# Moving two rotation passes of the queries behind the norm maxima, one copy ahead of a normalisation, and two weight loads to an earlier tile

## The chip, the cores and the metric

One Trainium2 chip, 8 cores, no communication between them. The time is the device time of the slowest core in microseconds (us). Each core has TensorE (matmuls), VectorE, ScalarE, GpSimd and SyncE; the last two issue the transfers here. The profile calls them PE (PEld its weight loads), DVE, ACT, POOL and SP.

## The reference

A pre-norm layer on x of [4, 2048, 2048]: attention with 16 query heads of 128 columns in 4 groups that share keys and values, and a gated feed-forward part with 8-bit weights.

```python
x = x + attn(layernorm(x));  x = x + ffn(layernorm(x))
q, k, v = x @ w_aq[g, h], x @ w_ak[g], x @ w_av[g];  q, k = rope(q), rope(k)
s = q @ k.T * 128 ** -0.5, causal;  r = sum over heads of softmax(s) @ v @ w_ao[g, h]
ffn = down(silu(gate(x)) * up(x)),  with W = (wq - 128) * scale
```

rope splits a head's 128 columns in halves: even * cos - odd * sin, and even * sin + odd * cos.

## The kernel before

**Work per core.** Two cores share a sequence. Each holds all 16 tiles of 128 rows of it, own tiles first, computes keys and values for all of them, and queries, attention output and feed-forward for its 8 own tiles (1024 rows). The order on each engine is written out by hand; counters (semaphores) tie the engines together, and each engine and each DMA queue takes its instructions in order.

**Stage A** (`stage_a`, lines 38 to 57, called once per engine with that engine's steps). `T(t)` transposes normalised tile t, `K(c, g)` makes the keys of group g for four tiles, `V(t)` the values of tile t, `Q(n)` a query half. The order is T(0) to T(3), then K(0,0), T(4), K(0,1), T(5), K(0,2), T(6), K(0,3), T(7), then K(1,0), T(8), V(0), K(1,1), T(9), V(1) and so on, and Q(0) and Q(1) between the last V.
- SyncE loads the x tiles (`x_load`, line 205). There are six places; `x_place` says which tile goes where. Tile 6 is the second fill of place 0, tile 7 the second fill of place 1, so `x_in[0] >= 32` means tile 6 has landed and `x_in[1] >= 32` tile 7.
- GpSimd loads key weights (lines 256, 259), then the four value weights `wv[0..3]` (line 262, 1 MB of float32 each, cast to bfloat16 on the way), then the first query weights once all tiles are normalised.
- VectorE: `norm_x(t)` takes the statistics of a tile (line 666), `rope_k` rotates keys, `max_k` takes the maximum of the keys' squared norms.
- ScalarE: `apply_x(t)` normalises tile t (line 567) when VectorE's statistics are there; `evict_xt(t)` copies the transposed tile from PSUM (line 574, two copies) and then calls `apply_x` for a later tile. `keys` of group 0 waits for the copies of tile 3 (`t_ev >= 8`, line 324). `values(0)` waits for each of the four value weights before its quarter (line 343).

**Attention** runs over 192 units, 12 for each head h (`U = 12 h + u`). Half 0 of the query rows has units 0 to 3, half 1 has units 4 to 11. In a unit's turn TensorE computes `scores(U)` (line 392), then `weighted(U - 2)` (414 values; 422 or 425 the sums, in bank 6), then a block of the next head's query projection (line 363, bank 7, in units 0 to 7), and in units 9 and 10 `norms_q` (line 377) for the even and the odd half of the next head's queries, also in bank 7. Scores of a unit wait for the exponential two units back. ScalarE computes the exponentials (line 626), copies a finished query half (`copy_q`, line 600, in units 4 and 8), and after units 3 and 11 inverts the sums (lines 635, 637). VectorE masks or sums each unit's probabilities (785, 791), scales the output (`evict_o`, 797), and for the next head's queries has for each half `part_q(0..3)`: three passes (693, 695, 698) that read the copy `qraw` and write t1, t2, and a sum (703) that writes `qT`. `max_q` (754) takes the maximum of the norms of a half out of bank 7; the odd half's norms wait for the even half's maximum. After the odd maximum ScalarE computes a bound and `bias_q` (766) the bias of the next head's exponentials, which unit 0 of that head waits for. The scores of units 0 to 3 read the even half of `qT`, those of unit 4 wait for the odd half. GpSimd squares the copies (line 272) and issues the query and output weights.

The odd half of the next head is b = 2h + 3. Before the change VectorE does `part_q(0, b)` in unit 8, `part_q(1, b)` and `part_q(2, b)` in unit 9, `part_q(3, b)` in unit 10, each behind that unit's mask, and `max_q` in units 10 and 11 ahead of the mask.

**Behind attention**: output projection (460), second norm and transposes (475), gate and up (492), down (523). The change touches none of it.

Of the kernel before, what the change touches and what calls it, by code (L numbers as in the profile page):

```python
# [14 lines left out]
NT = 16  # L15
OWN = 8
MCN = 16
HEADS = 16
# [15 lines left out]
def sems(nc, *names):  # L34
    return [nc.alloc_semaphore(n) for n in names]
# [32 lines left out]
def unit(U):  # L68

    h, u = U // NH, U % NH  # L70
    half, kp = ORDER[u]
    return h, u, half, kp, max(0, 128 * (kp - 4 * half))
# [9 lines left out]
def build():  # L82
# [84 lines left out]
    def bankb(b):  # L167
        return psb[:, b * 1024:(b + 1) * 1024]
# [3 lines left out]
    x_in = sems(nc, *(f"x_in{i}" for i in range(6)))  # L172
# [81 lines left out]
    def gpsimd(q):  # L254
        q.wait_ge(x_in[1], 16)
        q.dma_start(wk[0].ap(), dwk[0]).then_inc(wk_in[0], 16)
        q.wait_ge(x_in[3], 16)
        for g in range(1, G):
            q.dma_start(wk[g].ap(), dwk[g]).then_inc(wk_in[g], 16)
        q.wait_ge(x_in[1], 32)  # L260
        for i in range(4):
            q.dma_start(wv[i].ap(), dwv[i]).then_inc(wv_in[i], 16)
        q.wait_ge(xln_done, NT)
        for h in range(3):
            q.dma_start(wq[h].ap(), dwq[h]).then_inc(wq_in[h], 16)
        q.wait_ge(n2k_mm, 4 * G)
        for h in range(HEADS):
            for n in (2 * h, 2 * h + 1):
                q.wait_ge(qcp_done, n + 1)
                if h:  # L270
                    q.wait_ge(n2q_mm, n - 1)
                q.tensor_tensor(sqq[n % 2].ap(), qraw[n % 2].ap(), qraw[n % 2].ap(),  # L272
                                ALU.mult).then_inc(sqq_done, 1)
            q.wait_ge(q_mm, 2 * h + 2)
            if h + 3 < HEADS:
                q.dma_start(wq[h % 3].ap(), dwq[h + 3]).then_inc(wq_in[h % 3], 16)
            if h == 0:
                q.wait_ge(v_mm, NT)
                q.wait_ge(k_mm, 4 * G)
            if h < 12:  # L280
                q.dma_start(wo[h].ap(), dwo[h]).then_inc(wo_in0, 16)
        for h in range(12, HEADS):
            q.dma_start(wo[h].ap(), dwo[h]).then_inc(wo_in1, 16)
        for i in range(2 * HCN):
            if i == 4:
                q.wait_ge(o_done, 2 * HEADS)
                q.wait_ge(xln_done, NT)
            if i >= 8:
                q.wait_ge((g_mm, u_mm)[i % 2], (i - 8) // 2 + 1)
            q.dma_start(wt[i % 8].ap(), dwgu[i]).then_inc(wt_in[i % 8], 16)  # L290
        q.wait_ge(r_done, 4 * OWN)
        for i in range(4 * NGRP):
            if i >= 5:
                j = i - 5
                if j % NGRP >= NGRP - 2:
                    q.wait_ge(dt_mm, (j // NGRP + 1) * OWN)
                else:
                    q.wait_ge(d_mm, (j // NGRP) * (NGRP - 2) + j % NGRP + 1)
            q.dma_start(wd[i % 5].ap(), dwd[i]).then_inc(wd_in[i % 5], 16)
# [246 lines left out]
    def scalar(s):  # L546
# [15 lines left out]
        def apply_x(t):  # L562
            scale_and_offset(t, bn_step, rs_step)
            if t >= 3:
                s.wait_ge(t_mm, 2 * (t - 2))
            r = rst.ap()[:, (t % 3) * 4:(t % 3) * 4 + 4]
            s.activation(xln[t % 3].ap(), xst[x_place(t)[0]].ap(), AF.Identity, bias=r[:, 2:3],
                         scale=r[:, 1:2]).then_inc(xln_done, 1)

        def evict_xt(t):  # L570
            c, j = t // 4, t % 4
            for i in range(2):
                s.wait_ge(t_mm, 2 * t + i + 1)
                s.copy(bass.AP(xlT[c], 8 * i * 512 + j * 128,  # L574
                               [[MCN * 512, 128], [512, 8], [1, 128]]),
                       bankb(i)).then_inc(t_ev, 1)
            if t < 3:
                apply_x(t + 2)
            elif 4 <= t < NT - 1:
                apply_x(t + 1)  # L580

        def square_k(c, g):
# [32 lines left out]
        for U in range(NU + 2):  # L615
            h, u, half, kp, c0 = unit(U)
# [45 lines left out]
    def vector(v):  # L662
# [25 lines left out]
        def rope_part(k, src, c, col, step, n):  # L688

            cs, sn = cosT[c // 2].ap(), sinT[c // 2].ap()  # L690
            if k == 0:
                v.wait_ge(step, 4 * n)
                v.tensor_tensor(t1.ap(), src, cs[:, col:col + 512], ALU.mult).then_inc(step, 1)
            elif k == 1:
                v.tensor_tensor(t2.ap()[0:64, :], src[64:128, :], sn[64:128, col:col + 512],  # L695
                                ALU.mult).then_inc(step, 1)
            else:
                v.tensor_tensor(t2.ap()[64:128, :], src[0:64, :], sn[0:64, col:col + 512],  # L698
                                ALU.mult).then_inc(step, 1)

        def rope_add(dst, step, n):
            v.wait_ge(step, 4 * n + 3)
            v.tensor_tensor(dst, t1.ap(), t2.ap(), ALU.add).then_inc(step, 1)
# [36 lines left out]
        def part_q(k, n):  # L740
            if k == 0:
                v.wait_ge(qcp_done, n + 1)
                if n == 0:
                    v.wait_ge(kr_step, 64)
            if k < 3:
                rope_part(k, qraw[n % 2].ap(), n % 2, (n % 2) * 512, qr_step, n)
            else:
                rope_add(qT[(n // 2) % 2].ap()[:, (n % 2) * 512:(n % 2 + 1) * 512], qr_step, n)

        def max_q(n):  # L750
            h = n // 2
            v.wait_ge(n2q_mm, n + 1)
            qm = qmx.ap()[:, (h % 2) * 8:(h % 2) * 8 + 8]
            v.tensor_reduce(qm[:, n % 2:n % 2 + 1], bank(7), AX.X, ALU.max).then_inc(qmax_done, 1)  # L754
            if n % 2 == 0:
                return
            if h == 0:
                v.wait_ge(k2_step, 2)
            v.wait_ge(qmax_done, n + 1)
            g = h // 4  # L760
            v.tensor_scalar(qm[:, 2:4], qm[:, 0:2], k2s.ap()[:, 4 + g:5 + g], 1e-18,
                            ALU.mult, ALU.max).then_inc(qpr_done, 1)

        def bias_q(h):
            v.wait_ge(qb_step, 2 * h + 2)
            v.tensor_scalar(nbq.ap()[:, 2 * (h % 2):2 * (h % 2) + 2],
                            qmx.ap()[:, (h % 2) * 8 + 6:(h % 2) * 8 + 8], -1.0, OFF,
                            ALU.mult, ALU.add).then_inc(nbq_done, 1)
# [10 lines left out]
        def mask_or_sum(U):  # L779
            h, u, half, kp, c0 = unit(U)  # L780
            both = PT[U % 4].ap().rearrange("p (j q) -> p j q", j=2)
            if half == 0 or kp >= 4:
                diag = both[:, :, c0:c0 + 128]
                v.wait_ge(exp_done, U + 1)
                v.tensor_tensor(diag, diag, mask.ap().rearrange("p (j q) -> p j q", j=2),  # L785
                                ALU.mult).then_inc(mask_done, 1)
            else:
                v.wait_ge(exp_done, U + 1)
                if U >= 8:
                    v.wait_ge(pvz_mm, U - 3)  # L790
                v.tensor_tensor(psm[kp % 2].ap(), both[:, 0, :], both[:, 1, :],
                                ALU.add).then_inc(psm_done, 1)
# [7 lines left out]
        for U in range(NU + 2):  # L800
            h, u = U // NH, U % NH
            if h + 1 < HEADS and u in (10, 11):
                max_q(2 * h + 2 + (u == 11))
            if U < NU:
                mask_or_sum(U)
            if U >= 2 and (U - 2) % NH in (3, 11):
                evict_o(2 * ((U - 2) // NH) + ((U - 2) % NH == 11))
            if h + 1 < HEADS:
                a, b = 2 * h + 2, 2 * h + 3
                if u == 4:  # L810
                    part_q(0, a)
                    part_q(1, a)
                elif u == 5:
                    part_q(2, a)
                elif u == 6:
                    part_q(3, a)
                elif u == 8:
                    part_q(0, b)
                elif u == 9:
                    part_q(1, b)  # L820
                    part_q(2, b)
                elif u == 10:
                    part_q(3, b)
                elif u == 11:
                    bias_q(h + 1)

        def dequantize(i):
            v.wait_ge(wt_in[i % 8], 16 * (i // 8 + 1))
            v.tensor_scalar(wt[i % 8].ap(), wt[i % 8].ap(), -128.0, None,  # L829
                            ALU.add).then_inc(deq_done, 1)  # L830
# [148 lines left out]
```

## Time and profile before

| | |
|---|---|
| median of 3 runs | 1561.3 us (1560.12 to 1563.65) |
| profiled execution | 1565.94 us; span of its slowest core (5) 1564.3 us |
| spans of the 8 cores | 1550.5 to 1564.3 us, mean granted clock 0.990 to 0.997 |
| TensorE busy, core 5 | 1474.0 us, 94% |
| VectorE, ScalarE, GpSimd busy | 524.2, 411.5, 125.1 us |

How to read it: times are counted from the span's start on one core. A busy share says what an engine did, not whether the end depends on it; a wait of the engine that bounds a stage does. In the first 80 us TensorE is busy 35.8 us and the 16 transfer engines 98%; from 190 to 520 us, the attention, TensorE is busy 292 of 330 us; behind 520 us it hardly stops.

### The profile page before, as it was taken

To read this page: it belongs to the slowest core of one execution; us is meant where nothing else is said; L and a number is where in the kernel's file an instruction comes from. 1 tells how busy PE (TensorE), PEld (TensorE's weight loads), DVE (VectorE), ACT (ScalarE), POOL (GpSimd) and SP (SyncE) were. 2 spreads that over 40 slices of the span, in tenths; PEclk is the share of its full clock that TensorE was granted. 3 is DMA by queue.
4 is the path that set the end of the run, shared out by engine and by line. 5 is a ranking of instruction groups with operands and counts; after the bars stand their busy time and mean duration, and the time that the engine had idled before them with its cause. 6 is when DMAs were issued, how large, how long until landed. Compare 5 with 4: busy or idle time off the path is not lost.

```text
span 1564.3 us, 19685 instructions; the slowest of 8 cores (1550.5 to 1564.3 us)
## 1 busy us (share of the span) xinstructions
PE 1474.0 (94%) x7280; PEld 691.1 (44%) x7280; DVE 524.2 (34%) x915; ACT 411.5 (26%) x542; POOL 125.1 (8%) x208
## 2 busy tenths in 40 slices
PE   1799988898888999999999999999999999999998
PEld 1344444444444444444444444444444444444443
DVE  3865455555556334211111111111111113131313
ACT  5764266676666332300000000000000000000000
POOL 0000011111111000000000000000001000000000
PEclk9999999999999999999999999999999999999999
DMA  9922132223202953554444444454446135767662
GB/s 248 262 87 41 27 55 54 37 47 55 55 14 31 206 178 125 154 89 76 73 81 76 73 81 75 74 81 74 75 81 100 22 63 126 133 132 126 128 128 67
DMA packets 40123, 145.09 MB, mean 93 GB/s; under 512 B 4960, under 2 KB 5088, under 8 KB 35808
## 3 DMA queue, kind: packets, MB, share of 16 engines
q0 software_dynamic: 24768, 90.19, 34.8%
q1 hardware_dynamic: 15264, 53.66, 10.8%
q8 instruction: 61, 1.00, 0.3%
q14 instruction: 30, 0.25, 0.1%
HBM read 217.23 MB, written 16.78 MB: 150 GB/s over the span
## 4 chain that ended last, share of the span: by engine, by line
PE 88%; DMA 4%; DVE 3%; ACT 2%; issue 2%; SPq 0%; DVEq 0%; POOL 0%; ACTq 0%; POOLq 0%
PE ps L492 39%; PE ps L523 20%; PE ps L460 7%; PE ps L363 7%; PE ps L344 3%; PE ps L414 3%; PE ps L392 3%; PE ps L329 3%; DMA a_xst<-x_kv 2%; PE ps L425 2%; DMA a_wv<-w_v 2%; ACT a_PT L626 2%; DVE s_qmx L754 1%; DVE a_t L698 1%; DVE a_t L695 1%
## 5 line engine op out<-in xcount | busy, mean ns | idle before, releaser
L492 PE MATMUL ps<-c_x2T,d_wt 128*128 128x512 bf16 x2816 | 608.1, 379 | 1.7 <-ACT c_x2T L650 1.7
L492 PEld LDWEIGHTS ps<-c_x2T,d_wt 128*128 128x128 bf16 x2816 | 275.5, 98 | 333.9 <-issue 1.9
L523 PE MATMUL ps<-e_wd,d_gu 128*128 128x512 bf16 x1408 | 308.1, 383 | 1.6 <-DVE d_gu L859 1.6
L859 DVE SCALAR_TENSOR_TENSOR d_gu<-ps,s_sut,d_gsil 128x1024 bf16<-128x1024 f32 x44 | 56.5, 1284 | 502.8 <-PE ps L492 502.8
L523 PEld LDWEIGHTS ps<-e_wd,d_gu 128*128 128x128 bf16 x1408 | 138.7, 99 | 171.0 <-issue 15.0
L659 ACT ACTIVATE d_gsil<-ps,s_sgt 128x1024 f32<-128x1024 f32 x44 | 49.0, 1114 | 545.2 <-PE ps L492 545.2
L626 ACT ACTIVATE a_PT<-ps,s_nbq 128x1024 bf16<-128x1024 f32 x192 | 169.6, 901 | 81.3 <-PE ps L392 70.3
L363 PE MATMUL ps<-a_xlT,a_wq 128*128 128x512 bf16 x512 | 131.5, 382 | 0.5 <-DVE s_qmx L754 0.5
L460 PE MATMUL ps<-a_wo,a_oT 128*128 128x512 bf16 x512 | 114.9, 386 | 0.0
L290 POOL DMA_DIRECT2D d_wt<-w_gu x88 | 46.9, 536 | 648.7 <-PE ps L492 621.8
L852 DVE TENSOR_SCALAR e_wd<-e_wd 128x2048 bf16<-128x2048 bf16 x44 | 30.2, 692 | 200.5 <-DMA e_wd<-w_d 200.5
L392 PE MATMUL ps<-a_qT,a_KT 128*128 128x512 bf16 (+3 forms) x384 | 94.6, 328 | 2.5 <-ACT a_PT L626 2.5
L414 PE MATMUL ps<-a_PT,a_VT 128*128 128x512 bf16 (+3 forms) x384 | 94.6, 328 | 0.5 <-DVE a_PT L785 0.5
L460 PEld LDWEIGHTS ps<-a_wo,a_oT 128*128 128x128 bf16 x512 | 50.5, 99 | 61.0 <-issue 9.7
L329 PE MATMUL ps<-a_xlT,a_wk 128*128 128x512 bf16 x256 | 61.0, 394 | 11.3 <-ACT a_xlT L574 9.4
L363 PEld LDWEIGHTS ps<-a_xlT,a_wq 128*128 128x128 bf16 x512 | 48.1, 98 | 51.5 <-issue 6.3
L344 PE MATMUL ps<-a_wv,a_xlT 128*128 128x512 bf16 x256 | 58.9, 383 | 5.8 <-DMA a_wv<-w_v 5.8
L272 POOL TENSOR_TENSOR a_sqq<-a_qraw 128x512 bf16<-128x512 f32 x32 | 33.2, 1037 | 311.7 <-ACT a_qraw L600 311.7
L785 DVE TENSOR_TENSOR a_PT<-a_PT,s_mask 128x256 bf16<-128x256 bf16 x128 | 37.2, 291 | 58.5 <-ACT a_PT L626 56.7
L829 DVE TENSOR_SCALAR d_wt<-d_wt 128x2048 bf16<-128x2048 bf16 x88 | 56.6, 685 | 0.0
L425 PE MATMUL ps<-a_PT,s_ones 128*128 128x512 bf16 (+3 forms) x256 | 55.8, 300 | 0.0
L392 PEld LDWEIGHTS ps<-a_qT,a_KT 128*128 128x128 bf16 x384 | 36.1, 98 | 44.3 <-issue 8.6
(66 smaller groups left out, 826.4 us busy)
## 6 DMA issues: line engine op xcount, KB each, us to landing
d_wt<-w_gu POOLq DMA_DIRECT2D x88, 512.0 KB, 5.2
e_wd<-w_d POOLq DMA_DIRECT2D x44, 512.0 KB, 5.3
a_xst<-x_kv SPq DMA_DIRECT2D x16, 1024.0 KB, 14.1
a_wq<-w_q POOLq DMA_DIRECT2D x16, 512.0 KB, 5.3
a_wo<-w_o POOLq DMA_DIRECT2D x16, 512.0 KB, 7.3
c_xo<-x_kv SPq DMA_DIRECT2D x8, 1024.0 KB, 7.6
r_buf<-c_rt SPq DMA_DIRECT2D x8, 1024.0 KB, 4.7
e_rsl<-r_buf SPq DMA_DIRECT2D x32, 256.0 KB, 7.2
```

What stands on the lines that cost most here:

```text
L329: mm = e.matmul(bank(2 + i % 2), wk[g].ap()[:, mc * 128:(mc + 1) * 128], xlT[c].ap()[:, mc * 512:(mc + 1) * 512], start=(mc == 0), stop=(m ...
L344: mm = e.matmul(bank(4 + t % 2), xlT[c].ap()[:, mc * 512 + j * 128:mc * 512 + (j + 1) * 128], wv[mc // 4].ap()[:, (mc % 4) * 512:(mc % 4 + ...
L363: mm = e.matmul(bank(7), wq[h % 3].ap()[:, mc * 128:(mc + 1) * 128], xlT[c].ap()[:, mc * 512:(mc + 1) * 512], start=(mc == 0), stop=(mc == ...
L392: mm = e.matmul(bank(2 * (U % 2) + j)[:, c0:512], KT.ap()[:, g * T + j * 1024 + kp * 128: g * T + j * 1024 + (kp + 1) * 128], qT[h % 2].ap ...
L414: e.matmul(bank(4 + half)[:, c0:512], VT.ap()[:, (8 * j + kp) * 512 + g * 128:(8 * j + kp) * 512 + (g + 1) * 128], PT[U % 4].ap()[:, j * 5 ...
L425: mm = e.matmul(bank(6)[:, c0:512], ones.ap(), PT[U % 4].ap()[:, j * 512 + c0:(j + 1) * 512], start=(first and j == 0), stop=(last and j = ...
L460: mm = e.matmul(bank(n % 6), oT.ap()[:, h * 1024 + k * 128:h * 1024 + (k + 1) * 128], wo[h].ap()[:, p * 512:(p + 1) * 512], start=(h == 0) ...
L492: mm = e.matmul(bank(b0 + p), wt[(2 * hc + w) % 8].ap()[:, mc * 128:(mc + 1) * 128], x2T.ap()[:, mc * 1024 + p * 512:mc * 1024 + (p + 1) * ...
L523: return e.matmul(bank(t), guT[hc].ap()[:, t * 128:(t + 1) * 128], wd[i % 5].ap()[:, hh * 512:(hh + 1) * 512], start=(hc == 0), stop=(hc = ...
L626: s.activation(PT[U % 4].ap().rearrange("p (j q) -> p j q", j=2)[:, :, c0:512], bank(2 * (U % 2), 2).rearrange("p (j q) -> p j q", j=2)[:, ...
L829: v.tensor_scalar(wt[i % 8].ap(), wt[i % 8].ap(), -128.0, None, ALU.add).then_inc(deq_done, 1)
L859: v.scalar_tensor_tensor(guT[hc].ap(), bank(6 if hc % 2 else 2, 2), sut.ap()[:, hc:hc + 1], gsil[hc % 2].ap(), ALU.mult, ALU.mult).then_in ...
```

## The change

Three edits, each a change of order or of one wait; no instruction is added or removed.

1. `gpsimd`: loads `wv[0]` and `wv[1]` wait for x tile 6, `wv[2]` and `wv[3]` for x tile 7; before, all four waited for tile 7.
2. `evict_xt` on ScalarE: `apply_x(4)` is called after the copies of tile 3 and no longer after those of tile 2.
3. VectorE in attention: of the odd query half, pass 1 stands in unit 11 ahead of `bias_q`, pass 2 in unit 0 and the sum in unit 1 of the head that uses them; pass 0 stays in unit 8. In units 9 and 10 nothing of the rotation is left.

```diff
-        q.wait_ge(x_in[1], 32)
         for i in range(4):
+            q.wait_ge(x_in[i // 2], 32)
             q.dma_start(wv[i].ap(), dwv[i]).then_inc(wv_in[i], 16)
...
-            if t < 3:
+            if t < 2:
                 apply_x(t + 2)
-            elif 4 <= t < NT - 1:
+            elif 3 <= t < NT - 1:
                 apply_x(t + 1)
...
                 elif u == 8:
                     part_q(0, b)
-                elif u == 9:
+                elif u == 11:
                     part_q(1, b)
-                    part_q(2, b)
-                elif u == 10:
-                    part_q(3, b)
-                elif u == 11:
                     bias_q(h + 1)
+            if u < 2 and 1 <= h < HEADS:
+                part_q(2 + u, 2 * h + 1)
```

## Rows read from the trace of the kernel before

**Rows 1.** Waits of PE on core 5: total us, times, longest us.
```profile
PE ps L377 <- DVE s_qmx L754: 34.8, 15, 2.3
...
PE ps L329 <- ACT a_xlT L574: 9.4, 1, 9.4
...
PE ps L344 <- DMA a_wv<-w_v: 5.8, 2, 4.9
```

**Rows 2.** Timeline, a head's end: start us, us, instruction [idle before <-releaser].
```profile
247.34 0.69 DVE L695 TENSOR_TENSOR a_t<-a_qraw,a_sin 64x512 f32<-64x512 f32 x1
248.06 0.69 DVE L698 TENSOR_TENSOR a_t<-a_qraw,a_sin 64x512 f32<-64x512 f32 x1
248.77 0.69 DVE L754 TENSOR_REDUCE s_qmx<-ps 128x1 f32<-128x512 f32 x1
...
249.61 0.38 PE L377 MATMUL ps<-a_sqq,s_ones 128*128 128x512 bf16 x1 [2.32 <-DVE s_qmx L754]
...
251.79 0.29 DVE L785 TENSOR_TENSOR a_PT<-a_PT,s_mask 128x256 bf16<-128x256 bf16 x1 [0.45 <-ACT a_PT L626]
...
252.18 0.17 DVE L766 TENSOR_SCALAR s_nbq<-s_qmx 128x2 f32<-128x2 f32 x1
252.50 1.48 ACT L626 ACTIVATE a_PT<-ps,s_nbq 128x1024 bf16<-128x1024 f32 x2 [0.42 <-DVE s_nbq L766]
```

**Rows 3.** Timeline, the start of the head that ends in rows 2.
```profile
231.78 1.48 ACT L626 ACTIVATE a_PT<-ps,s_nbq 128x1024 bf16<-128x1024 f32 x2 [0.42 <-DVE s_nbq L766]
...
233.42 0.60 ACT L635 ACTIVATE a_lnz<-ps 128x512 f32<-128x512 f32 x1 [0.16 <-PE ps L425]
...
234.18 0.49 PE L392 MATMUL ps<-a_qT,a_KT 128*128 128x384 bf16 x2
...
234.84 0.69 DVE L797 TENSOR_TENSOR a_oT<-ps,a_lnz 128x512 bf16<-128x512 f32 x1 [1.19 <-ACT a_lnz L637]
234.94 0.59 PE L425 MATMUL ps<-a_PT,s_ones 128*128 128x512 bf16 x2
...
237.32 0.59 PE L392 MATMUL ps<-a_qT,a_KT 128*128 128x512 bf16 x2
```

**Rows 4.** Timeline of the first 90 us.
```profile
29.59 1.93 PE L309 MATMUL ps<-s_ident,a_xln 128*128 128x128 bf16 x16 [3.00 <-ACT a_xlT L574]
...
38.85 1.90 ACT L574 COPY a_xlT<-ps 128x1024 bf16<-128x1024 bf16 x2
...
40.90 5.00 PE L329 MATMUL ps<-a_xlT,a_wk 128*128 128x512 bf16 x16 [9.38 <-ACT a_xlT L574]
...
62.72 2.46 DVE L666 BATCH_NORM_STATS2 s_bn<-a_xst 128x6 f32<-128x512 f32 x4
...
71.39 1.89 PE L344 MATMUL ps<-a_wv,a_xlT 128*128 128x512 bf16 x8
...
80.06 1.86 PE L344 MATMUL ps<-a_wv,a_xlT 128*128 128x512 bf16 x4 [4.90 <-DMA a_wv<-w_v]
```

**Rows 5.** Line 262, the four value loads.
```profile
L262 POOL DMA_DIRECT2D a_wv<-w_v x4: 532/552/567, 49.2 to 50.7; - x4
...
DMA to landing us min/median/max: 12.9/20.9/29.2
```

**Rows 6.** The chain that ended last: start us, us, the landing of x tile 7.
```profile
18.82 29.83 DMA a_xst<-x_kv
```

**Rows 7.** Line 205 in the window 8 to 16 us: x tile 6.
```profile
L205 SPq DMA_DIRECT2D a_xst<-x_kv x1: 328/328/328, 14.7 to 14.7; - x1
...
DMA to landing us min/median/max: 30.0/30.0/30.0
```

**Rows 8.** Timeline, the last head, unit 2.
```profile
505.90 0.48 PE L392 MATMUL ps<-a_qT,a_KT 128*128 128x384 bf16 x2 [0.51 <-ACT a_PT L626]
```

**Rows 9.** Timeline of the first query half: GpSimd's squaring and VectorE's pass 0.
```profile
175.91 1.03 POOL L272 TENSOR_TENSOR a_sqq<-a_qraw 128x512 bf16<-128x512 f32 x1 [41.09 <-ACT a_qraw L600]
176.00 1.49 DVE L693 TENSOR_TENSOR a_t<-a_qraw,a_cos 128x512 f32<-128x512 f32 x1 [3.02 <-ACT a_qraw L600]
```

## Prediction

> **What bounds the kernel now.** I read the list of waits of the tensor engine first. The reader is to see there that three of its lines belong to what the diff touches: 34.8 us in 15 waits of line 377 for the maxima of line 754, 9.4 us of line 329 for the copies of line 574, 5.8 us of line 344 for the value weights [rows 1]. The rest of attention and the feed-forward stages run with the tensor engine busy and are untouched. Then I read the timeline of one head's end and of the next head's start [rows 2, 3], because 15 equal waits of 2.3 us are one pattern repeated, and last the timeline and the landings of the first 80 us [rows 4 to 7]. All rows are from core 5, the slowest. Letters used below: a head has units 0 to 11; its odd query half needs four VectorE steps, pass 0, 1, 2 (lines 693, 695, 698) and the sum (line 703).
>
> **Part 1, the rotation passes.** TensorE cannot start the norms of the odd half (line 377) before the maximum of the even half (line 754) has read the one PSUM bank both use. That maximum stands on VectorE behind pass 1 and pass 2: they start at 247.34 and 248.06, the maximum at 248.77, and TensorE goes on at 249.61 after 2.32 us idle [rows 2]. The norms of the even half were in the bank long before: all of TensorE's wait is VectorE's queue. The change takes both passes out. The maximum then starts at 247.34, 1.43 us earlier, and TensorE at 248.18. The wait shrinks from 2.3 to 0.9; it does not vanish, because the maximum itself (0.69) and the mask of unit 9 ahead of it stay. 15 heads x 1.43 = **21.5 us**.
>
> What is late next. No step is dropped; three are moved, and none issues a DMA. I carry every row of the head's start into the next head with the old period, 252.50 - 231.78 = 20.72, less 1.43, so plus 19.29 [rows 2, 3].
> - Pass 1 now stands at unit 11 ahead of the bias (line 766). The mask of unit 11 moves to 250.36 and ends at 250.65, pass 1 (0.72 with its gap) ends at 251.37, the bias at 251.57, and the exponential of unit 0 starts at 251.72, where the plain shift gives 251.07: 0.65 us late. The pair of exponentials (1.48) ends at 253.20. TensorE's scores of unit 2 need the first of them and stand at 234.18 + 19.29 = 253.47: hidden, with 0.3 us or more to spare.
> - Behind that pair ScalarE takes the logarithm of the sums (line 635, 0.60), now 253.25 to 253.85. TensorE's line 425, which reuses bank 6, stands at 254.23: hidden by 0.4.
> - Pass 2 follows the mask of unit 0 and pass 3 (the sum) follows the eviction of line 797 at unit 1. That eviction is 0.5 late, 254.66 to 255.35, and the sum ends at about 256.1. The scores of unit 4 are the first reader of the odd half, at 237.32 + 19.29 = 256.61: hidden by 0.5.
> If any of these covers is gone, its lateness comes straight off the 1.43. I take no loss, and keep up to 0.5 us per head for the range.
>
> The last head has no query blocks between its units, and there TensorE does wait for the exponentials, 0.51 us at unit 2 [rows 8]. So the 0.65 us of the late exponential counts in full, and the sum (0.69) stands ahead of its unit 4: at least 0.65, at most 1.34. I take 1.3, since the chain of that head has no slack at either place. Part 1 nets 21.5 - 1.3 = **20.2 us**.
>
> **Part 2, the value weights.** Today all four loads wait for x tile 7, which lands at 18.82 + 29.83 = 48.65 [rows 6]; GpSimd issues at 49.2, and they land 12.9 to 29.2 us after issue, the last at 79.9 [rows 5]. Line 344 starts at 71.39 and waits for the third and fourth, the fourth until 80.06 [rows 4]. Tile 6 lands 30.0 us after its issue at 14.7, at 44.7 [rows 7]. The first two loads go out 48.65 - 44.7 = 3.95 us earlier. Loads three and four still wait for tile 7, but the queue is in order and one load takes (79.9 - 62.1) / 3 = 5.9 us, so their issue at about 49 is in time and all four move up together: the last to about 75.9. Nothing on GpSimd's queue behind the loads is waiting: the query loads wait for the whole normalisation.
>
> What it costs: the x tiles share the transfer engines. One x tile alone took 3.95 us (44.7 to 48.65), and under both streams a 1 MB weight took 5.9. Four more microseconds of sharing put x tile 8 back by about 4 x (1 - 3.95 / 5.9) x 5.9 / 3.95 = 2 us. Its statistics started at 62.72 without a wait [rows 4], so tile 8 is there by 64.7 at worst, and part 3 below gives TensorE's preceding work a lead; even if line 344 kept its 71.39, its first three quarters need 2.6 us and it would stand waiting at 74.0 for the load at 75.9. So the last value load stays the bound, and TensorE leaves it **4.0 us** earlier. Bounds: nothing, if the load is held back by work ahead of it in the queue; and 5.8 us [rows 1] plus 0.9 if it vanishes: the four matmuls behind the wait took 1.86 us at the low clock, the eight ahead of it 1.89 [rows 4]. I take the lead of tile 6 over tile 7, which is the nearest row.
> The Trainium skill (DMA: Bandwidth & Descriptors, section Queues, rings and completion order) says that each transfer engine takes turns between the queues that have work, packet by packet. By that rule the early weights come at the price of the x tiles, as the 3.95 and 5.9 us here agree.
>
> **Part 3, the fourth tile's copy.** The two copies of tile 3 (line 574) were done at 38.85 because the application of tile 4, whose data landed late, stood ahead of them on ScalarE; the transposes had ended at 31.5 [rows 4]. Now they run at about 30.8 to 32.7, and the keys of group 0 can start near 33 instead of 40.90. Tile 4's application, which ends at 38.9 just ahead of the copies' old place, is not delayed: the copies are done before its data is normalised. VectorE's first key rotation moves up by some 5 us. But everything gained has to pass the value loads of part 2, which are bound by transfers, not by this chain. **Priced at nothing** beyond part 2; what it pays for is the cover used there. If the loads were early, it could show up to 3 us more; a loss is excluded, since nobody waits for what moves back.
>
> **The sum.** 20.2 + 4.0 + 0 = 24.2 us. The profiled execution took 1565.9 us (span 1564.3), so 1541.7 for one like it. It lies 4.6 above the median of the runs shown, 1561.3; the moved waits are the same in each run, so the forecast is 1561.3 - 24.2 = **1537.1 us**.
>
> **Rivals.**
> - The weights do not come earlier, or another core, on which tile 6 leads tile 7 by less, becomes the slowest. For: all transfer engines are loaded in this stretch. Against: GpSimd did stand idle for tile 7. Only part 1 is left: 1561.3 - 20.2 = 1541.1. Chance 0.20.
> - The wait moves to the head's start: one of the covers of 0.3 to 0.5 us does not hold, and 0.5 us of the 1.43 is given back. For: three chains come close together. Against: each was hidden by its own row. 1537.1 + 15 x 0.5 = 1544.6. Chance 0.13.
> - Slower: VectorE and GpSimd block each other. One pass 0 beside GpSimd's squaring took 1.49 us where the others take about 0.7 [rows 9]. If the three moved passes met GpSimd, each would be 0.8 us longer: the exponential of unit 0 comes 1.45 late, the mask of unit 1 and the sum about 2 us late, and TensorE loses some 2.0 us per head against 1.43 gained: 1561.3 + 15 x 0.6 + 1.3 - 4.0 = 1567.6. It decides from about 0.7 us per pass. Against: squarings follow a copy of the query block, in units 4 and 8, and no moved pass is there. Chance 0.02. The Trainium skill (SBUF — State Buffer, section SBUF: two separate sides) has the rule: a VectorE operation with two SBUF inputs and a GpSimd operation that reads SBUF lock each other out; the 1.49 us agrees.
> - The change does not do what it says: line 377 waits for something that the wait list hides behind the maximum, such as the square. Then only part 2 is left, 1557.3. Chance 0.02.
>
> **How the numbers follow.** The forecast itself has 0.63, with its own range 1533.5 to 1540. The range reaches down to a value wait gone whole (2.7 more) and a last head that loses 0.65 (0.7 more), 1533.7, 1532.5 with the spread of runs, and up through the first rival to the second, 1545. A difference under 0.2% (3.1 us) can hardly be told from no change here. Faster takes the forecast and all but the slower rival: 0.96; same 0.02; slower 0.02.
>
> **What would show it.** In the wait list line 377 falls to about 0.9 us x 15, 13 us in all; the period of a head is 19.3; no new line of 15 waits (392, 414 or 425) appears. The first value load is issued near 45 and the last lands near 76; the keys of group 0 start near 33. Wrong would be: a wait of line 392 at unit 2 or 4 in each head, the last value load still near 80, or an x tile on which TensorE waits between 80 and 170 us.

## The result and the profile after

| | before | after |
|---|---|---|
| median of all four executions | 1562.5 us | 1536.0 us |
| median of the three undisturbed | 1561.3 us | 1535.7 us |
| undisturbed executions | 1560.1, 1561.3, 1563.7 | 1534.9, 1535.7, 1536.4 |
| profiled execution, slowest core | 1565.9, span 1564.3 (core 5) | 1535.7, span 1534.1 (core 3) |
| spans of the 8 cores | 1550.5 to 1564.3 | 1527.4 to 1534.1 |

The ratio of after to before is 0.9833, 95% interval 0.9811 to 0.9856. In some executions one die runs slower; they stand in the first row of this table alone and are left out of every other time and ratio here.

The forecast was 1537.1 us, and the total came within 1.1 to 1.4 us of it. So close an agreement is luck and no proof of the sum: two of its terms were off, by about 5 us the one way and 4 us the other, and the errors cancelled. To see it, each profiled execution is cut at two places on each core, the first matmul of line 363 (end of the first stage) and the first of line 460 (end of attention). Means over the 8 cores, in us:

| | first stage ends | attention lasts | last value load lands | x tile 8 lands |
|---|---|---|---|---|
| before | 169.2 | 348.0 | 78.6 | 57.6 |
| after | 169.7 | 322.7 | 75.9 | 67.5 |
| forecast for after | 165.2 | 327.8 | 74.6 | at worst 59.6 |

The forecast's row is its terms taken off the row of before (4.0; 20.2; 4.0; 2). Attention gained 25.3 us where 20.2 was said, the first stage nothing where 4.0 was said. (The two profiled executions differ by 30.2 us, more than the medians. On the mean 2.7 us of that lie behind attention: there cores 4 to 7 of before take 1043.1 to 1044.8 us, with granted clocks of 0.84 to 0.89 in single slices of 10 us, where its other cores and all cores of after take 1037.5 to 1039.6. The change touches nothing there, and no other kernel of this study shows it.)

**Where TensorE waits.** The list of waits after, core 3: total us, times, longest us.

```profile
PE ps L309 <- ACT a_xln L567: 17.8, 3, 14.8
PE ps L317 <- DVE s_kmx L708: 11.5, 2, 9.5
PE ps L377 <- DVE s_qmx L754: 11.4, 15, 0.8
...
PE ps L329 <- ACT a_xlT L574: 3.2, 2, 1.9
PE ps L392 <- ACT a_PT L626: 2.6, 5, 1.2
...
PE ps L392 <- DVE a_qT L703: 1.2, 1, 1.2
```

Against [rows 1], line 377 fell from 34.8 to 11.4 us. The waits of line 329 for the copies fell from 9.4 to 3.2 us, those of line 344 for the value weights (5.8) are gone, but line 317, the norms of the keys, now waits 9.5 us once. No line with 15 waits is new.

**A head's end,** timeline after, core 3, the same head as [rows 2]: start us, us, instruction, idle before and releaser.

```profile
244.25 0.28 DVE L785 TENSOR_TENSOR a_PT<-a_PT,s_mask 128x256 bf16<-128x256 bf16 x1
244.45 0.68 DVE L754 TENSOR_REDUCE s_qmx<-ps 128x1 f32<-128x512 f32 x1
...
245.28 0.38 PE L377 MATMUL ps<-a_sqq,s_ones 128*128 128x512 bf16 x1 [0.77 <-DVE s_qmx L754]
...
247.46 0.29 DVE L785 TENSOR_TENSOR a_PT<-a_PT,s_mask 128x256 bf16<-128x256 bf16 x1 [0.67 <-ACT a_PT L626]
...
247.78 0.69 DVE L695 TENSOR_TENSOR a_t<-a_qraw,a_sin 64x512 f32<-64x512 f32 x1
248.50 0.17 DVE L766 TENSOR_SCALAR s_nbq<-s_qmx 128x2 f32<-128x2 f32 x1
...
250.57 0.49 PE L392 MATMUL ps<-a_qT,a_KT 128*128 128x384 bf16 x2
...
253.71 0.59 PE L392 MATMUL ps<-a_qT,a_KT 128*128 128x512 bf16 x2
```

The maximum starts right behind the mask, and TensorE goes on 0.77 us after it stopped (2.32 in [rows 2]). Pass 1 and the bias stand in unit 11 as planned. The scores of unit 2 (250.57) and unit 4 (253.71) carry no idle time: the covers of 0.3 and 0.5 us held. Line 377 comes again at 475.38 us, 12 heads later, so a head takes (475.38 - 245.28) / 12 = 19.17 us; 19.3 was said.

**The last head,** timeline after, core 3, units 2 and 4, where the forecast put a loss of 1.3 us:

```profile
480.18 0.48 PE L392 MATMUL ps<-a_qT,a_KT 128*128 128x384 bf16 x2 [1.16 <-ACT a_PT L626]
...
483.28 0.59 PE L392 MATMUL ps<-a_qT,a_KT 128*128 128x512 bf16 x2 [1.22 <-DVE a_qT L703]
```

At unit 2 the wait is 1.16 instead of 0.51 [rows 8], 0.65 more; at unit 4 it is 1.22, for the sum, where before it was 0.48 for an exponential (core 5, at 508.26 us), 0.74 more. Together 1.4 us.

**The first stage,** timeline after, core 3, with the landing of x tile 8 (line 205, the one issued at 24.3 us) in a fence of its own:

```profile
33.36 5.68 PE L329 MATMUL ps<-a_xlT,a_wk 128*128 128x512 bf16 x16 [1.25 <-ACT a_xlT L574]
...
46.81 1.06 POOL L262 DMA_DIRECT2D a_wv<-w_v  x2 [25.13 <-DMA a_xst<-x_kv]
...
69.38 2.47 DVE L666 BATCH_NORM_STATS2 s_bn<-a_xst 128x6 f32<-128x512 f32 x4 [9.74 <-DMA a_xst<-x_kv]
...
76.17 0.59 PE L317 MATMUL ps<-a_sqk,s_ones 128*128 128x512 bf16 x1 [9.52 <-DVE s_kmx L708]
...
78.26 5.44 PE L344 MATMUL ps<-a_wv,a_xlT 128*128 128x512 bf16 x16
```

```profile
L205 SPq DMA_DIRECT2D a_xst<-x_kv x1: 3720/3720/3720, 24.3 to 24.3; - x1
...
DMA to landing us min/median/max: 44.9/44.9/44.9
```

The keys of group 0 start at 33.36, as said (40.90 in [rows 4]). The value loads are issued from 46.8 instead of 49.2 [rows 5]. But x tile 8 lands at 24.3 + 44.9 = 69.2. VectorE takes its instructions in order, and the statistics of tile 8 stand ahead of the maximum of the key norms; VectorE idles 9.74 us for the tile, TensorE 9.52 us for VectorE, and the values of tile 0 begin at 78.26 instead of 71.39 [rows 4, core 5]. All four value weights are there by then: no wait of line 344 is left, because its chain came later, not because the stage got shorter.

### The profile page after: what moved, and what is told of

Same layout as the page of the kernel before. It is cut to its first block, busy times and chain, and to the rows that moved or that the text cites. A ratio compares the mean times of both kernels' runs of the same rounds, so it can differ in the third digit from the quotient of the medians.

```text
span 1534.1 us, 19688 instructions; the slowest of 8 cores (1527.4 to 1534.1 us)
## 1 busy us (share of the span) xinstructions
PE 1465.9 (96%) x7280; PEld 689.7 (45%) x7280; DVE 524.2 (34%) x915; ACT 408.6 (27%) x542; POOL 125.2 (8%) x208
## 4 chain that ended last, share of the span: by engine, by line
PE 88%; DMA 4%; DVE 3%; ACT 3%; issue 2%; SPq 0%; DVEq 0%; ACTq 0%
PE ps L492 40%; PE ps L523 20%; PE ps L363 7%; PE ps L460 6%; PE ps L344 4%; DMA a_xst<-x_kv 4%; PE ps L414 3%; PE ps L392 3%; PE ps L329 2%; PE ps L425 2%; ACT a_PT L626 2%; DMA c_xo<-x_kv 1%; DVE s_qmx L754 1%; DVE s_bn L666 1%; PE ps L309 1%
## 5 line engine op out<-in xcount | busy, mean ns | idle before, releaser
L523 PE MATMUL ps<-e_wd,d_gu 128*128 128x512 bf16 x1408 | 304.1, 379 | 1.6 <-DVE d_gu L857 1.6
L460 PE MATMUL ps<-a_wo,a_oT 128*128 128x512 bf16 x512 | 111.8, 379 | 0.0
L850 DVE TENSOR_SCALAR e_wd<-e_wd 128x2048 bf16<-128x2048 bf16 x44 | 30.2, 692 | 199.9 <-DMA e_wd<-w_d 199.9
```

The source lines that it names most:

```text
L460: mm = e.matmul(bank(n % 6), oT.ap()[:, h * 1024 + k * 128:h * 1024 + (k + 1) * 128], wo[h].ap()[:, p * 512:(p + 1) * 512], start=(h == 0) ...
L523: return e.matmul(bank(t), guT[hc].ap()[:, t * 128:(t + 1) * 128], wd[i % 5].ap()[:, hh * 512:(hh + 1) * 512], start=(hc == 0), stop=(hc = ...
```

## The experiments

Each is a difference to the kernel named; ratios are to the kernel before.

**1. The rotation passes alone.** Kernel before with the third part of the diff (VectorE's `part_q` order), nothing else.

> Kernel before with the third edit alone (rotation passes). Forecast's reason: 15 x 1.43 us off line 377 and about 1.3 us lost in the last head, so 20.2 us faster than before. Rival, formed from the trace of the changed kernel: the wait falls by 23.4 us, the last head gives 1.4 back, and two stretches of low clock in attention, about 1.7 us each, are gone with the 2.3 us waits, so 25 us faster and no slice of attention below full clock.

Ratio 0.9845 (0.9822 to 0.9869), 1539.1 and 1539.4 us. Attention lasts 322.7 us, the same as after, so all of the 25.3 us is this edit. No slice of attention has a granted clock below 1.00. By the length of attention the rival (25) holds and the forecast's 20.2 does not; the ratio alone, 20 to 28 us, says less.

**2. The value weights alone.**

```diff
-        q.wait_ge(x_in[1], 32)
         for i in range(4):
+            q.wait_ge(x_in[i // 2], 32)
```

> Kernel before with the first edit alone (two value loads released by x tile 6). Forecast's reason: the last value load lands about 4 us earlier and line 344 is left 4 us earlier, x tile 8 comes 2 us later and nobody notices, 4 us faster. Rival: x tile 8 comes 8 to 10 us later, because the two small scale loads ahead of it take turns with the weights; the statistics of tile 8 and the maxima behind them stall, and the time is within 2 us of before.

Ratio 0.9993 (0.9982 to 1.0003). Tile 8 lands at 68.9 on the mean (66.4 to 70.9 over the cores) against 57.6 (55.2 to 61.2) before; the last value load moves from 78.6 to 77.4 only. The list of waits of its slowest core (0):

```profile
PE ps L317 <- DVE s_kmx L708: 6.5, 2, 5.8
```

So the edit delays tile 8 by itself, by 11 us, and buys nothing.

**3. The copy alone.** `if t < 2` and `elif 3 <= t` in `evict_xt`.

> Kernel before with the second edit alone (copy of tile 3 ahead of the application of tile 4). Both: the keys of group 0 start about 8 us earlier, the value loads still end near 77 to 82, time within 1.5 us of before. If the chain of keys and not the loads bounded the stage on the slowest cores, it would be 3 us or more faster.

Ratio 1.0007 (0.9995 to 1.0019): nothing, as priced. The keys of group 0 start at 33.1 us on the mean instead of 41.1, the last value load lands at 81.2. The chain is earlier and waits for the weights instead (core 5):

```profile
PE ps L344 <- DMA a_wv<-w_v: 10.0, 3, 5.4
```

One thing was in no expectation: from 40 to 90 us the mean granted clock is 0.83 with this edit and 0.95 in the kernel before (0.87 after, 0.95 in experiment 2). Whether the lower clock costs time in a stage that waits for transfers is not shown.

**4. Both edits of the first stage,** without the passes.

> First and second edit together, the passes as before. Forecast's reason: 4 us faster than before. Rival: within 2 us of before, with TensorE waiting some 9 us at line 317 behind the late x tile 8.

Ratio 0.9998 (0.9987 to 1.0009). The cover that the copy was to give does not help either; line 317 waits 7.2 us at once on core 7, and tile 8 lands at 67.9. The part of the sum that said 4.0 is refuted; it is nothing within 2 us.

**5. Two small loads behind the x tiles.** What else is on SyncE's queue? Between x tile 7 and tile 8 it issues two tables of cosines and sines (512 KB each) and the two scale tables of the feed-forward (22 KB each, 128 rows of 176 bytes). The trace shows when the second scale table has landed, here KB and us from issue to landing in before, core 5 (issued at 20.8), and in after, core 3 (issued at 21.4):

```profile
s_sut<-s_up_t SPq DMA_DIRECT2D x1, 22.0 KB, 32.6
```

```profile
s_sut<-s_up_t SPq DMA_DIRECT2D x1, 22.0 KB, 41.2
```

On the mean of the 8 cores the sine table lands at 51.9 before and 54.6 after, the second scale table at 52.5 and 61.1, tile 8 at 57.6 and 67.5. Of the 9.9 us, 5.9 arise between the sine table and this small load. The experiment is kernel after with the two scale tables issued behind the last x tile:

```diff
-                y.dma_start(sgt.ap(), dsg).then_inc(sc_in, 16)
-                y.dma_start(sut.ap(), dsu).then_inc(sc_in, 16)
...
+        y.dma_start(sgt.ap(), dsg).then_inc(sc_in, 16)
+        y.dma_start(sut.ap(), dsu).then_inc(sc_in, 16)
```

> The changed kernel with the two loads of the feed-forward scales (22 KB each, 128 short rows) issued behind the last x tile, not between tiles 7 and 8. If it is these small loads that hold x tile 8 back when value weights run beside them: tile 8 lands at 62 us or earlier in place of 66 to 70, the wait of line 317 is gone, stage A ends 3 to 6 us earlier, time 3 to 6 us below the changed kernel. If it is the sharing by bytes: tile 8 still lands at 65 or later and the time is that of the changed kernel within 1.5 us.

Tile 8 lands at 60.4 on the mean (57.5 to 64.6), 7 us earlier than after, although the bytes that share the engines are the same. Core 7, waits and timeline:

```profile
PE ps L344 <- DMA a_wv<-w_v: 6.6, 2, 5.1
PE ps L317 <- DVE s_kmx L708: 3.7, 3, 1.8
```

```profile
62.34 2.47 DVE L666 BATCH_NORM_STATS2 s_bn<-a_xst 128x6 f32<-128x512 f32 x4 [2.13 <-DMA a_xst<-x_kv]
...
79.78 1.87 PE L344 MATMUL ps<-a_wv,a_xlT 128*128 128x512 bf16 x4 [5.09 <-DMA a_wv<-w_v]
```

The wait of line 317 is mostly gone, and the value load takes its place. The first stage ends at 168.0 on the mean, 1.7 earlier than after, not 3 to 6. The time is 1534.9 us, ratio 0.9822 (0.9804 to 0.9839): 0.8 us below after, within what runs can tell, and not 3 to 6. Where tile 8 lands came as expected for small loads as the cause; what it is worth was over-estimated, since the weights are next. The other kernels with this edit (experiments 10 and 12) land tile 8 at 60.9 and 61.7 and end the first stage at 167.5 and 166.7.

**6. The same in the kernel before.**

> The kernel before with the same two loads moved. There they ran while no value weights did, so with small loads as the cause they cost under 1 us: tile 8 at most 1.5 us earlier, the last value load within 1 us, time within 1.5 us of before. If the small loads are slow by themselves, tile 8 comes 5 us or more earlier here too.

Ratio 0.9994 (0.9984 to 1.0004). Tile 8 lands at 56.1 instead of 57.6, no more than single traces differ (57.1 to 59.3 in before and experiments 1, 3 and 11). The value weights are not absent here: they are issued from 48.4 us on the mean, ahead of tile 8's landing, but only 4.1 us ahead of the second small load's (52.5). In after they are issued from 45.1, and that load lands at 61.1. So the small loads hold tile 8 up by 7 us only where the value weights are issued these 3 us earlier. By these single traces it also parts the delay in two: with the small loads out of the way, the first two edits put tile 8 back by 60.4 - 56.1 = 4.3 us, and the other 5.6 of the 9.9 come only with the small loads there.

**7. The small loads twice.** Kernel after with two more loads of the same tables, into tiles that nobody reads, behind the first two.

> The changed kernel with the two small scale loads issued twice, the second time into tiles that nobody reads. If each small load beside the value weights costs x tile 8 its own delay (about 7 us for the two, by the run with the scales late), tile 8 lands 5 us or more later again, at 72 us or more, and the time is 4 to 9 us above the changed kernel. If the scales were only a marker of the sharing, 44 KB more change the landing by under 1 us.

Tile 8 lands at 69.1, 1.6 us later than after, and the time is 1536.4 (1535.7 after; both ratios are 0.9833). On the mean the first pair has landed by 61.2, as in after, the second by 65.8; tile 8 follows 3.3 us behind, where in after it follows 6.4 behind. Neither expectation is met: not 4 us or more, and not nothing. Taking the two small loads away gives 7 us, adding two more costs 1.6, so their effect is not proportional to their number. In what way they hold the tile up stays open.

**8. One pass back ahead of the maximum.** Kernel after with pass 1 in unit 9, so that line 377 waits longer by one pass.

```diff
-                elif u == 11:
+                elif u == 9:
                     part_q(1, b)
+                elif u == 11:
                     bias_q(h + 1)
```

> The changed kernel with pass 1 back in unit 9, ahead of the maximum. The wait of line 377 should be about 0.77 + 0.72 = 1.5 us in each of 15 heads, so 10.8 us slower than the changed kernel if only the waits count. If the granted clock falls already with waits of 1.5 us as it did with 2.3, attention shows one or two stretches of it again and the loss is 12.5 to 14 us.

1545.9 us, ratio 0.9896 (0.9879 to 0.9914), 10.2 slower than after. Line 377 waits 22.2 us in 15 times, 10.8 more than after; attention lasts 332.8, 10.1 more. One pass costs its own duration, 0.72 x 15, and no more; on no core does a matmul of line 363 take over 500 ns.

**9. Both passes back, the sum not.**

```diff
-                elif u == 11:
+                elif u == 9:
                     part_q(1, b)
+                    part_q(2, b)
+                elif u == 11:
                     bias_q(h + 1)
-            if u < 2 and 1 <= h < HEADS:
-                part_q(2 + u, 2 * h + 1)
+            if u == 1 and 1 <= h < HEADS:
+                part_q(3, 2 * h + 1)
```

> The changed kernel with pass 1 and pass 2 back in unit 9, the sum still in unit 1 of the next head. The wait of line 377 is 2.2 to 2.3 us again, 34 us in all. If the low clock in attention comes with waits of that length, one or two stretches of it return, matmuls of line 363 reach 630 ns, and attention takes 347 to 348 us, as before the change. If it had come from something else that the change removed, attention is 344 to 345 us and no matmul is above 380 ns.

Ratio 1.0001 (0.9990 to 1.0012); attention lasts 348.9. So the whole gain hangs on the two passes. The second pass costs 348.9 - 332.8 = 16.1 us, the first 10.1, though the waits of line 377 grow about alike (22.2 to 34.8, and 11.4 to 22.2). Its slowest core (7), windows of 10 us: busy time of PE, PEld, DVE, ACT, POOL with their instructions, granted clock, DMA share, GB/s.

```profile
220.00:230.00 10.00, 9.13 (x53) 4.52 (x51) 6.63 (x14) 8.11 (x11) 3.14 (x4) 1.00 0.10 9
230.00:240.00 10.00, 8.55 (x35) 3.86 (x36) 4.49 (x11) 5.12 (x8) 0.00 (x0) 0.83 0.49 98
240.00:250.00 10.00, 10.00 (x62) 5.47 (x61) 5.39 (x12) 7.21 (x10) 1.70 (x2) 1.00 0.00 1
```

The middle slice has a granted clock of 0.83 and 35 matmul records instead of 53 and 62: the clock fell to its lower level for a while. On all 8 cores of this kernel and of the kernel before some matmul of line 363 takes over 500 ns (379 at the upper level); on none of after, of experiments 1 and 8 or of the other kernels whose line 377 waits 0.8 us or less.

**10. The maximum ahead of the mask.** Of the 0.77 us that is left, the mask and pass 0 are ahead of the maximum on VectorE. Kernel of experiment 5, with the even maximum in unit 9 ahead of the mask, and pass 0 behind it:

```diff
-            if h + 1 < HEADS and u in (10, 11):
+            if h + 1 < HEADS and u in (9, 11):
                 max_q(2 * h + 2 + (u == 11))
...
-                elif u == 8:
+                elif u == 9:
                     part_q(0, b)
```

> As the run with the scales late, and the maximum of the even half in unit 9 ahead of that unit's mask, with pass 0 of the odd half behind the mask. If VectorE's queue is all that line 377 waits for, its 0.77 us fall to 0.1 or 0.2 and the time is some 9 to 10 us below the run with the scales late. If the exponential of unit 10 or the masks take the place of the wait, 3 us or less.

1520.8 us, ratio 0.9732 (0.9717 to 0.9748), 14.1 below experiment 5. Line 377 is no longer in the list of waits, attention lasts 310.6 instead of 322.7. Core 6:

```profile
240.72 0.68 DVE L754 TENSOR_REDUCE s_qmx<-ps 128x1 f32<-128x512 f32 x1
...
241.55 0.38 PE L377 MATMUL ps<-a_sqq,s_ones 128*128 128x512 bf16 x1
```

The matmul starts without idle time. The gain in attention, 12.1, is the 11.5 us of waits of line 377 and 0.6 more. That is above the 9 to 10 expected, since the wait went to nothing. The other 2 us lie outside attention, 0.5 of them in the first stage, and are not explained. The mask and pass 0 were moved together; what each is worth was not run. This and experiment 12 are the fastest kernels of the study, 2.7% below the kernel before.

**11. The same with the first stage of before.** Kernel before, the passes as in experiment 1, the maximum as in experiment 10; value weights, copy and small loads as before.

> The kernel before with the moved passes and the maximum ahead of the mask, and with the first stage as before. Attention as in the run with the maximum ahead, 310.6 us. If the first two edits and the late scales are worth their mean of about 1 to 2 us, the time is 1522 to 1523; if they are worth the 4 us of the forecast, 1525.

1523.6 us, ratio 0.9750 (0.9735 to 0.9765), attention 310.6. Its interval and that of experiment 10 (0.9717 to 0.9748) overlap: the three edits of the first stage together are worth about 2.8 us by the medians, at the edge of what runs can tell.

**12. The bias ahead of pass 1.** Kernel of experiment 10 with `bias_q(h + 1)` ahead of `part_q(1, b)` in unit 11: the exponential of unit 0 need not wait for the pass.

> As the run with the maximum ahead, with the bias ahead of pass 1 in unit 11. The exponential of unit 0 comes 0.65 us earlier in each head. If that lateness is hidden in all heads but the last, only the wait of 1.2 us at unit 2 of the last head falls, to 0.5, and the time is at most 1 us better. If it cost something in each head, 5 us or more.

1522.0 us, ratio 0.9740 (0.9724 to 0.9755); attention lasts 310.4 instead of 310.6. The 0.65 us by which pass 1 makes the exponential late is covered in 14 heads and shows in the last one alone (longest wait of line 392 for the exponentials 0.9 instead of 1.2; 0.5 was expected, and why it is more is open). The time is not better, but about 1 us above experiment 10, within the intervals.

## Why the prediction was right or wrong

**Part 1, the wait of line 377: right in mechanism, a little small.** The forecast left 0.9 us, and 0.77 is left. It moved the maximum up by two whole passes (1.43), from 248.77 to 247.34, and kept the rest of the row. The wait shrank by 23.4 / 15 = 1.56 each. The carried row had pass 1 start 0.32 us behind the mask's start (247.02); the maximum in its place starts 0.20 behind it (244.25, 244.45). That is 0.12 of the 0.13 per head by which the forecast was short, 15 x 0.13 = 1.9 in all.

**Part 1, what is late next: right.** The covers at unit 2, line 425 and unit 4 held in all heads. The last head lost 0.65 + 0.74 = 1.4 for 1.3. The rivals in which a wait moves to the head's start, or VectorE and GpSimd block each other, did not come.

**Part 1, the clock: the term that was missing.** 23.4 - 1.4 = 22.0; attention gained 25.3; 3.3 are left. Kernel before, core 5, windows of 10 us, columns as above:

```profile
320.00:330.00 10.00, 10.00 (x59) 5.12 (x57) 5.78 (x12) 7.91 (x12) 2.90 (x4) 1.00 0.00 0
330.00:340.00 10.00, 7.68 (x32) 3.32 (x31) 5.21 (x13) 4.99 (x8) 0.24 (x1) 0.83 0.57 108
```

and its matmuls of line 363 in the grouped lines (min/median/max ns), then those of after, core 3:

```profile
L363 PE MATMUL ps<-a_xlT,a_wq x512: 376/379/634, 171.5 to 495.9; 128*128 128x512 bf16 x171
```

```profile
L363 PE MATMUL ps<-a_xlT,a_wq x512: 376/379/379, 171.8 to 471.1; 128*128 128x512 bf16 x171
```

Before, the slice at 0.83 begins with a wait of line 377 of 2.32 us (it ends at 332.65), and a second one, at 480 to 490 us, follows another such wait (it ends at 479.35); each core has two such stretches in attention, one core three. After, none of them is there. A slice at 0.83 means that a third of it went at the lower level of 1.2 GHz, if the rest was at 2.4: (1 - 0.83) / 0.5 = 0.34, 3.4 us at half speed, which costs 1.7 us. Twice that is 3.4, and 3.3 were missing. The lengths of attention say the same: core 2 of before, the one with three stretches, takes 349.5 us and no other more than 348.1; core 7 of experiment 9, with three, takes 350.3 and the others 348.7 or 348.8. A stretch costs about 1.5 us. Experiments 8 and 9 bear it out: with waits of 1.5 us the clock never falls and attention grows by less than the waits; with waits of 2.3 us the low slices are back and it grows by 3.5 us more than the waits (16.1 against 12.6). The forecast counted waits only, and read 2.3 us fifteen times as fifteen equal rows; two of the fifteen cost nearly twice as much. Which two differs between cores, and why those is open.

**Part 2, the value weights: wrong.** The last load did come earlier, by 2.7 us on the mean, for 4.0 said. The step that failed is the price of it: tile 8 was put back by "about 2 us", worked out from bytes (3.95 us per tile alone, 5.9 per MB under both streams) as if tile 8 were the next load behind tile 7. Two 512 KB tables and the two small loads stand between them. It was put back by 9.9 us (57.6 to 67.5; 11.3 in experiment 2): 4.3 without the small loads, still twice what was said, and 5.6 more with them (experiments 5 and 6). The forecast then held that TensorE's preceding work has a lead and the load stays the bound. Its sign against itself was an x tile on which TensorE waits between 80 and 170 us; the wait came ahead of that, until 76.2 us, and not at the tile's own transposes but at line 317, by way of VectorE's order. It also read the wait for the weights on core 5 alone (5.8 us): in the same trace cores 0, 3 and 7 have no wait of line 344 for them at all, and cores 1, 2, 4 and 6 have 3.1 to 5.9. The Trainium skill (DMA: Bandwidth & Descriptors, section Queues, rings and completion order) says that each transfer engine takes turns between the queues that have work, a packet from each. The forecast quoted it and then reckoned by bytes all the same. Its direction agrees with experiment 5, where taking 44 KB in rows of 176 bytes from ahead of tile 8 brought the tile 7 us forward while the weights' queue was busy, and with experiment 6, where it brought 1.5 us; that doubling them adds only 1.6 us (experiment 7) is not what turns alone would give.

**Part 3, the copy: right.** The keys start at 33.4 for "near 33"; alone it is worth nothing. The fall of the clock in the first stage (experiment 3) was not in the forecast.

**The sum.** 25.3 + 0 against 20.2 + 4.0. The kernel gained through one edit; the rival in which the weights bring nothing was right in what it said of them (its time, 1541.1, missed by the same 5 us of attention). On single executions the end of the first stage scatters by 3 us: three kernels with the same first stage (before, experiments 1 and 11) end it at 169.2, 171.2 and 168.3. So the two first-stage edits (169.7 on the mean of after and experiments 4, 8 and 9) are nothing within that. The scatter is that of the transfers: where tile 8 lands by 61.7 us (before and experiments 1, 3, 5, 6, 10, 11, 12), the stage ends 90.0 to 91.6 us behind the last value load; where it lands at 67.5 or later (after and experiments 2, 4, 7, 8, 9), 92.9 to 95.2. In after that is 93.8 against 90.5 in before: the 2.7 us that the load came earlier were spent on the wait for tile 8. By the ratios of after and of experiment 1, 0.9833 and 0.9845, the two edits are worth at most a few us.

## What to carry to other kernels

When a wait recurs, ask what stands on the releasing engine's queue ahead of the releaser and can stand behind it: two passes were worth 25 us, and the mask and one more pass another 12. Read a wait that is to be removed on every core before pricing it. Before a load is brought forward, list every load on the other queues that is under way or queued then, the small ones with short rows too, and find out what stands behind the landing of each in the in-order queue of the engine that reads it. And when the total agrees with a forecast, cut the time at the stages before believing the sum.

## What the runs showed of the hardware

- With waits of TensorE of 2.3 us every 20.7 us its granted clock fell in two or three of the 15 places on each core (0.83 in a slice of 10 us), with 1.5 to 1.7 us lost each; with waits of 1.5 us and of 0.8 us in the same places it never fell.
- A 1 MB load landed 7 us earlier (67.5 to 60.4) when two 22 KB loads of 176-byte rows no longer stood ahead of it, but only where 1 MB loads on a second queue had been issued from 45.1 us; where they were issued from 48.4, it was 1.5 us (57.6 to 56.1). The second of the small loads landed at 61.1 in the one case and at 52.5 in the other. Two more of them cost 1.6 us, so the effect is not proportional to their number.
